# Half-length rotary chunks, values for two head pairs in one pass, and a direct weight conversion

**Profiler page.** The page is one execution under the profiler, slowest core; times in us unless marked ns, Lnnn a source line. Parts: engine busy times, 40 slices in busy tenths (PEclk is TensorE's granted clock), DMA queues, the critical chain, the costliest instruction groups (busy, mean ns, idle before and its releaser), DMA issues.

```text
span 4324.8 us, 41040 instructions; the slowest of 8 cores (4296.4 to 4324.8 us)
## 1 busy us (share of the span) xinstructions
PE 2944.6 (68%) x13952; PEld 1211.2 (28%) x13952; DVE 845.0 (20%) x1856; ACT 1437.5 (33%) x1219; POOL 124.7 (3%) x186
## 2 busy tenths in 40 slices
PE   1276666666676666676666665777777968687787
PEld 1132231231231231222322321333332424233332
DVE  3331131131221321321320411111011111111111
ACT  2206516426436336256156165111111111111111
POOL 0000000000010010010010000000000000000000
PEclk9977877868968878878778878888988989889899
DMA  4222021021020130120131000533343424343333
GB/s 112 71 37 34 5 43 24 13 41 19 17 44 11 20 47 5 25 47 0 25 69 22 20 0 16 119 104 121 94 136 98 140 93 136 100 132 104 121 116 108
DMA packets 229689, 269.11 MB, mean 62 GB/s; under 512 B 102736, under 2 KB 151888, under 8 KB 229232
## 3 DMA queue, kind: packets, MB, share of 16 engines
q1 hardware_dynamic: 136704, 218.18, 16.7%
q0 software_dynamic: 92784, 48.33, 7.4%
HBM read 241.25 MB, written 35.65 MB: 64 GB/s over the span
## 4 chain that ended last, share of the span: by engine, by line
PE 44%; ACT 24%; DMA 12%; DVE 8%; issue 8%; SPq 3%; ACTq 0%; DVEq 0%; POOL 0%; POOLq 0%
ACT SCR L556 11%; PE S L536 9%; ACT SCR L570 8%; PE S L811 8%; PE S L823 7%; DMA SCR<-wsc 6%; PE C L426 4%; PE C L611 3%; DMA SCR<-SCR 3%; SPq L99 3%; PE S L792 3%; PE S L764 2%; PE S L881 2%; DMA SCR<-x 2%; ACT rct L464 1%
## 5 line engine op out<-in xcount | busy, mean ns | idle before, releaser
L536 PE MATMUL S<-SCR 64*128 64x512 bf16 (+3 forms) x2304 | 448.4, 437 | 509.4 <-ACT SCR L556 256.7
L611 PE MATMUL C<-SCR 128*128 128x512 bf16 (+3 forms) x2304 | 644.4, 420 | 113.8 <-DVE SCR L585 61.3
L556 ACT ACTIVATE SCR<-S 128x3072 bf16<-128x3072 f32 x224 | 611.6, 2730 | 308.3 <-PE S L536 308.3
L570 ACT ACTIVATE SCR<-S 128x1536 bf16<-128x1536 f32 (+3 forms) x320 | 381.3, 1194 | 797.2 <-PE S L536 787.5
L811 PE MATMUL S<-xnT,SCR 128*128 128x512 bf16 x1536 | 381.3, 393 | 11.7 <-DMA SCR<-wsc 10.2
L376 PE MATMUL S<-xnT,SCR 128*128 128x512 bf16 x1024 | 279.8, 437 | 133.5 <-DVE SCR L384 132.4
L823 PE MATMUL S<-xnT,SCR 128*128 128x512 bf16 x1536 | 365.6, 381 | 0.0
L833 ACT ACTIVATE xnT<-S 128x512 bf16<-128x512 f32 x192 | 114.6, 597 | 741.5 <-PE S L811 741.5
L536 PEld LDWEIGHTS S<-SCR 64*128 64x128 bf16 x2304 | 128.9, 102 | 828.9 <-issue 792.0
L611 PEld LDWEIGHTS C<-SCR 128*128 128x128 bf16 x2304 | 208.3, 107 | 520.5 <-issue 406.0
L585 DVE TENSOR_TENSOR SCR<-SCR,tri_s 128x128 bf16<-128x128 bf16 x512 | 81.2, 220 | 1149.5 <-ACT SCR L570 1149.1
(11 more groups left out here) (74 smaller groups left out, 1657.6 us busy)
## 6 DMA issues: line engine op xcount, KB each, us to landing
SCR<-wsc SPq DMA_DIRECT2D x384, 256.0 KB, 3.1
SCR<-wsc SPq DMA_DIRECT2D x384, 128.0 KB, 2.1
wsc<-SCR POOLq DMA_DIRECT2D x72, 256.0 KB, 2.3
ctxT<-x SPq DMA_DIRECT2D x32, 512.0 KB, 4.2
SCR<-SCR SPq DMA_DIRECT2D x256, 64.0 KB, 2.0
SCR<-x SPq DMA_DIRECT2D x32, 512.0 KB, 5.4
out<-SCR SPq DMA_DIRECT2D x32, 512.0 KB, 2.9
SCR<-wg_l POOLq DMA_DIRECT2D x24, 256.0 KB, 4.4
```

The lines of the kernel that those rows point to most:

```text
L536: S_=Sreg, i_=it, kl=klo: te.matmul(S_[0:128, o:o + w_], Kg[kl:kl + 64, j * 128:(j + 1) * 128], Qg[kl:kl + 64, i_ * 512 + r_: i_ * 512 + r ...
L556: etok = E("act", lambda sc, P_=Pb: sc.activation(P_[:, 0:3072], S6.ap()[:, 0:3072], AF.Exp, scale=0.125), after=(specs[0][9], specs[1][9] ...
L570: etok = E("act", lambda sc, w_=wexp, h_=h2, P_=Pb: sc.activation(P_[:, h_ * 1536: h_ * 1536 + w_], S6.ap()[:, h_ * 1536: h_ * 1536 + w_], ...
L611: sp=(is_diag and kk == len(grp) - 1): te.matmul(C_.ap()[0:128, r_:r_ + w_], Vt[:, j * 130 + v_: j * 130 + v_ + 128], P_[:, h_ * 1536 + o: ...
```

**Starting point.**

| quantity | value |
| --- | --- |
| median time of 3 runs | 4340.45 us |
| the profiled execution's own time | 4327.82 us |
| its span, slowest core | 4324.8 us |
| spans of the eight cores | 4296.4 to 4324.8 us |
| TensorE matmul busy | 2944.6 us (68%) |
| VectorE busy | 845.0 us (20%) |
| ScalarE busy | 1437.5 us (33%) |
| GpSimd busy | 124.7 us (3%) |
| mean granted TensorE clock, slowest core | 0.846 of full speed |
| chain that ended last, by engine | PE 44%, ACT 24%, DMA 12%, DVE 8%, issue 8%, SPq 3% |
| value matmuls (L426) | 2048, 218.7 us busy |
| query and key matmuls (L376) | 1024, 279.8 us busy, idle before them 133.5 us, 132.4 us of it until DVE L384 |
| staging of the converted weights (pool queue) | 72 loads and 72 stores of 256 KB |

**Reference program.**

```python
# x is (8, 4096, 1024) float32, D_MODEL 1024, 16 heads of 64, HIDDEN 3072
xn = _layernorm(x, axis=-1)
q = _apply_rope(split_heads(xn @ Wq.T + bq))
k = _apply_rope(split_heads(xn @ Wk.T + bk))
v = split_heads(xn @ Wv.T + bv)
scores = where(causal, q @ k.T / sqrt(64), -inf)
s = merge_heads(softmax(scores) @ v) @ Wo.T + bo
h = silu(xn @ wg.T) * (xn @ wu.T)      # wg, wu, wd = int32 / 127
g = silu(h @ wd.T)
return x + s * g
```

**Patch.** The change has three parts. CH goes from 1024 to 512, so the rotary step has eight chunks for the queries and eight for the keys of a group, and the buffers of its intermediates are half as long. The values are computed in even groups only, for that group and the next one: the matmuls have 256 columns, two copies take the result to two value tiles, and `wv_sl` holds the weights of two groups. The pieces of the feed-forward weights go from int32 in DRAM to bf16 in DRAM in one transfer each, with neither the SBUF buffer nor a wait. The row of value biases moves to another tensor.

```diff
-    CH = min(1024, S)
+    CH = min(512, S)
     NCH = S // CH
...
+        bvs = rct.ap()[0:1, 1024:2048]
...
-        Vt = SCR.ap()[:, 2 * S:2 * S + VT_COLS + VT_PAD]
-        base = 2 * S + VT_COLS + VT_PAD
+        VT_HALF = VT_COLS + VT_PAD
+        Vt2 = [SCR.ap()[:, 2 * S + h * VT_HALF: 2 * S + (h + 1) * VT_HALF]
+               for h in range(2)]
...
-        wv_sl = SCR.ap()[:, base + 11264:base + 12288]
-        stg = [SCR.ap()[:, base + 12288: base + 13312] for i in range(2)]
+        wv_sl = SCR.ap()[:, base + 9728:base + 11776]
...
         def qkv_v(g):
             for jt in range(nJT):
-                reg = (C0 if jt % 2 == 0 else C1).ap()[:, 0:128]
+                reg = (C0 if jt % 2 == 0 else C1).ap()[:, 0:256]
                 bank = b_C[jt % 2]
                 for dc in range(NDC):
                     E("pe", lambda te, j=jt, d=dc, r=reg: te.matmul(
                         r[:, :], xnT.ap()[:, d * S + j * 128: d * S + j * 128 + 128],
-                        wv_sl[:, d * 128:(d + 1) * 128],
+                        wv_sl[:, d * 256:(d + 1) * 256],
...
-                    r[:, :], onesr.ap()[:, :], bvs[:, g_ * 128:(g_ + 1) * 128],
+                    r[:, :], onesr.ap()[:, :], bvs[:, g_ * 128:(g_ + 2) * 128],
...
-                et = E("dve", lambda v, d_=dstv, s_=srcv: v.tensor_copy(
-                    d_[:, :, 0:64], s_[:, :, :]),
-                    after=(mmt,) + b_Vt.wr(), signal=True)
+                et = E("dve", lambda v, d_=dst0, s_=srcv: v.tensor_copy(
+                    d_[:, :, 0:64], s_[:, 0, :, :]),
+                    after=(mmt,) + b_Vt2[0].wr(), signal=True)
                 bank.addr(et)
-                b_Vt.addw(et)
+                b_Vt2[0].addw(et)
+                et = E("dve", lambda v, d_=dst1, s_=srcv: v.tensor_copy(
+                    d_[:, :, 0:64], s_[:, 1, :, :]),
+                    after=(mmt,) + b_Vt2[1].wr(), signal=True)
+                bank.addr(et)
+                b_Vt2[1].addw(et)
...
-                c1 = DMA("pool", cv_s, dst, src, after=b_stg[sl].wr())
-                b_stg[sl].setw(c1)
-                c2 = DMA("pool", sc_s, wsc[tt, hc], stg[sl], after=b_stg[sl].rd())
-                b_stg[sl].addr(c2)
+                dstp = (wsc[tt, hc].rearrange("p (a c) -> p a c", a=NDC, c=128)
+                        if tt < 2 else wsc[tt, hc])
+                DMA("pool", sc_s, dstp, srcp)
...
             qkv_qk(g, "q")
             qkv_qk(g, "k")
-            qkv_v(g)
+            if g % 2 == 0:
+                qkv_v(g)
```

More of the change, by code:

```diff
@@ L177, in build_program @@
         VT_PAD = 64
-        Vt = SCR.ap()[:, 2 * S:2 * S + VT_COLS + VT_PAD]
-        base = 2 * S + VT_COLS + VT_PAD
+        VT_HALF = VT_COLS + VT_PAD
+        Vt2 = [SCR.ap()[:, 2 * S + h * VT_HALF: 2 * S + (h + 1) * VT_HALF]
+               for h in range(2)]
+        Vt2f = SCR.ap()[:, 2 * S: 2 * S + 2 * VT_HALF]
+        base = 2 * S + 2 * VT_HALF
         rsc_a = SCR.ap()[:, base:base + CH]
-        rsc_b = SCR.ap()[:, base + 1024:base + 1024 + CH]
-        t1b = SCR.ap()[:, base + 2048:base + 2048 + CH]
-        Pslot = [SCR.ap()[:, base + 3072 + i * 3072: base + 3072 + (i + 1) * 3072]
+        rsc_b = SCR.ap()[:, base + 512:base + 512 + CH]
+        t1b = SCR.ap()[:, base + 1024:base + 1024 + CH]
+        Pslot = [SCR.ap()[:, base + 1536 + i * 3072: base + 1536 + (i + 1) * 3072]
                  for i in range(2)]
-        wq_sl = SCR.ap()[:, base + 9216:base + 10240]
-        wk_sl = SCR.ap()[:, base + 10240:base + 11264]
-        wv_sl = SCR.ap()[:, base + 11264:base + 12288]
-        stg = [SCR.ap()[:, base + 12288: base + 13312] for i in range(2)]
-        free0 = base + 13312
-        bvs = SCR.ap()[0:1, free0:free0 + 1024]
-        assert free0 + 1024 <= 28672, "SCR overflow (P1)"
+        wq_sl = SCR.ap()[:, base + 7680:base + 8704]
+        wk_sl = SCR.ap()[:, base + 8704:base + 9728]
+        wv_sl = SCR.ap()[:, base + 9728:base + 11776]
+        assert base + 11776 <= 28672, "SCR overflow (P1)"
         xsl = [ctxT.ap()[:, i * 2048:(i + 1) * 2048].bitcast(F32) for i in range(3)]
@@ L239, in build_program @@
         b_xnT, b_ctxT = B(), B()
-        b_Qg, b_Kg, b_Vt = B(), B(), B()
+        b_Qg, b_Kg = B(), B()
+        b_Vt2 = [B(), B()]
         b_rsa, b_rsb, b_t1 = B(), B(), B()
@@ L245, in build_program @@
         b_xnb0 = [B(), B()]
-        _bstg = B()
-        b_stg = [_bstg, _bstg]
         b_ln, b_lnag, b_lnsq = B(), B(), B()
@@ L278, in build_program @@
         eps_tok = E("pool", lambda g: g.memset(epsv.ap()[:, :], 1e-5), signal=True)
[L279 to L283, removed]
+        vt3h = [Vt2[h][:, 0:VT_COLS].rearrange("p (t c) -> p t c", t=nJT, c=130)
+                for h in range(2)]
+        E("pool", lambda g: g.memset(Vt2[0][:, VT_COLS:VT_HALF], 0.0), signal=True)
+        E("pool", lambda g: g.memset(Vt2[1][:, VT_COLS:VT_HALF], 0.0), signal=True)
+        E("pool", lambda g: g.memset(vt3h[0][:, :, 64:65], 1.0), signal=True)
+        E("pool", lambda g: g.memset(vt3h[0][:, :, 129:130], 1.0), signal=True)
+        E("pool", lambda g: g.memset(vt3h[1][:, :, 64:65], 1.0), signal=True)
+        mem_tok = E("pool", lambda g: g.memset(vt3h[1][:, :, 129:130], 1.0), signal=True)
+        b_Vt2[0].addw(mem_tok)
+        b_Vt2[1].addw(mem_tok)
         rr = lambda ap: ap.rearrange("a p c -> p a c")
@@ L289, in build_program @@
         b_wk.setw(t)
-        t = DMA("pool", wvs_s, wv_sl.rearrange("p (a c) -> p a c", a=NDC, c=128), rr(wv_l[0]))
+        wv4 = wv_sl.rearrange("p (a b c) -> p a b c", a=NDC, b=2, c=128)
+        t = DMA("pool", wvs_s, wv4[:, :, 0, :], rr(wv_l[0]))
         b_wv.setw(t)
+        t = DMA("pool", wvs_s, wv4[:, :, 1, :], rr(wv_l[1]))
+        b_wv.addw(t)
         p0ps = [S6_bf[:, 0:1024], S6_bf[:, 1024:2048]]
@@ L437, in qkv_v @@
                 b_wv.addr(mmt)
-                dstv = vt3[:, jt, :].rearrange("p (b c) -> p b c", b=2, c=65)
-                srcv = reg.rearrange("p (b c) -> p b c", b=2, c=64)
-                et = E("dve", lambda v, d_=dstv, s_=srcv: v.tensor_copy(
-                    d_[:, :, 0:64], s_[:, :, :]),
-                    after=(mmt,) + b_Vt.wr(), signal=True)
-                bank.addr(et)
-                b_Vt.addw(et)
+                dst0 = Vt2[0][:, jt * 130: jt * 130 + 130].rearrange(
+                    "p (b c) -> p b c", b=2, c=65)
+                dst1 = Vt2[1][:, jt * 130: jt * 130 + 130].rearrange(
+                    "p (b c) -> p b c", b=2, c=65)
+                srcv = reg.rearrange("p (h b c) -> p h b c", h=2, b=2, c=64)
+                et = E("dve", lambda v, d_=dst0, s_=srcv: v.tensor_copy(
+                    d_[:, :, 0:64], s_[:, 0, :, :]),
+                    after=(mmt,) + b_Vt2[0].wr(), signal=True)
+                bank.addr(et)
+                b_Vt2[0].addw(et)
[4 more added lines that the diff above has]
+                b_Vt2[1].addw(et)
         sgrp = [0]
@@ L491, in attention @@
         def attention(g):
+            b_Vt = b_Vt2[g % 2]
+            Vt = Vt2[g % 2]
             for it in range(nIT):
@@ L638, in emit_conversions @@
                 if tt == 0:
-                    src = wg_l[hc].rearrange("a p c -> p a c")
+                    srcp = wg_l[hc].rearrange("a p c -> p a c")
                 elif tt == 1:
-                    src = wu_l[hc].rearrange("a p c -> p a c")
+                    srcp = wu_l[hc].rearrange("a p c -> p a c")
                 else:
-                    src = wd_l[hc]
-                dst = (stg[sl].rearrange("p (a c) -> p a c", a=NDC, c=128)
-                       if tt < 2 else stg[sl])
-                c1 = DMA("pool", cv_s, dst, src, after=b_stg[sl].wr())
-                b_stg[sl].setw(c1)
-                c2 = DMA("pool", sc_s, wsc[tt, hc], stg[sl], after=b_stg[sl].rd())
-                b_stg[sl].addr(c2)
+                    srcp = wd_l[hc]
+                dstp = (wsc[tt, hc].rearrange("p (a c) -> p a c", a=NDC, c=128)
+                        if tt < 2 else wsc[tt, hc])
+                DMA("pool", sc_s, dstp, srcp)
         for g in range(NG):
@@ L661, in build_program @@
                     b_Kg.addr(tk0)
-                tv0 = early_dump("Vt0", Vt, [128, VT_COLS], BF16)
+                tv0 = early_dump("Vt0", Vt2[0][:, 0:VT_COLS], [128, VT_COLS], BF16)
                 if tv0 is not None:
-                    b_Vt.addr(tv0)
+                    b_Vt2[0].addr(tv0)
             ptoks = None
@@ L670, in build_program @@
                          rr(wk_l[g + 1]), after=b_wk.wr())
-                tv = DMA("pool", wvs_s, wv_sl.rearrange("p (a c) -> p a c", a=NDC, c=128),
-                         rr(wv_l[g + 1]), after=b_wv.wr())
-                ptoks = (tq, tk, tv)
+                ptoks = [tq, tk]
+                if g % 2 == 1:
+                    tv = DMA("pool", wvs_s, wv4[:, :, 0, :], rr(wv_l[g + 1]),
+                             after=b_wv.wr())
+                    tv2 = DMA("pool", wvs_s, wv4[:, :, 1, :], rr(wv_l[g + 2]),
```

(6 more changed lines are left out.)

**Estimate beforehand.** The prediction took a serial chain through the rotary step's single buffers to set the pace of the projection stages, with neither TensorE nor VectorE full. It summed 4340 + 265 - 60 to about 4545 us and predicted 4540 us, range 4470 to 4590 us.

**After the run.** Slower: a run takes 5.9% more time than it did.

The changed kernel takes 4584.37 us, the median of ten runs (4577.04 to 4676.61), and the kernel before 4338.81 us on the same chips. The ratio is 1.0592, with a 95% interval of 1.057 to 1.0615. Of the 4340.45 us before, that is 257 us more, or 4597 us, where the forecast had 200 us more (4540 us, at most 4590 us). All ratios in this document, and the times that are compared with each other, leave out executions in which the cores of one die ran at a lower clock.

What follows compares the result with a forecast made beforehand.

Steps and rivals of the forecast that it cites:

- the rotary chunk cut from 1024 to 512 columns: Query and key projections: a half-length chunk takes about 5.6 us, 11.2 us in place of 7.07 us; 64 long chunks add about 265 us.
- the round trip of the swap: Rotary step: the four transfers' round trip is mostly latency, about 4.0 us per half-length chunk, and is paid twice as often.
- The step that failed: Feed-forward weight conversions: they leave GpSimd's waits and the SBUF staging but run under the attention; counted as nothing.
- The gain on the values: Value projections: four vanished stages save 91 to 150 us, 256-column tiles give back 33 to 93 us; net gain about 60 us.
- A wide tile: Value projections kept in four groups: a tile with 256 columns takes about 1.9 us at the lower clock or 0.97 us at the higher.
- the term put at nothing: Feed-forward weight conversions, said to run under the attention, which issues no transfers of its own; nothing counted.
- the other two: The remaining terms of the sum: plus 265 us for the halved rotary chunk and minus 60 us for the values.
- The strongest way to the other side: Rotary swaps land in 3.0 us, not 4.07 us: chain adds 136 us, values gain 90 us, about 4385 us; within 2%: 0.05.

**Why the prediction was right in its direction and short in its size.**

**The main cause is the rotary chunk cut from 1024 to 512 columns, worth 271 us, and this was foreseen.** The rotary step has one buffer for each intermediate, so a chunk is a chain: bias add, a swap by four SBUF-to-SBUF transfers, two more VectorE operations. Halving it leaves VectorE's wait for the swap as it was (3.28 us before, 3.40 us after; the transfers took a median of 2.0 us to land with 64 KB and 1.8 us with 32 KB) and doubles the number of waits from 64 to 128. The kernel before with nothing but the short chunk took 4590.5 us against 4319.75 us (ratio 1.0623), and the changed kernel with the long chunk put back took 4312.74 us in place of 4584.37 us. Both say 271 to 272 us. The forecast had 265 us, from 5.6 us for a short chunk; it takes 5.74 us, since each of the last two steps takes 0.53 us and not 0.45 us (VectorE's operation on 512 columns takes 0.42 us, where half of 0.69 us would be 0.35 us). The forecast called the round trip of the swap mostly latency, which it is for the chunk; but about half of it is the issuing of four transfers one after another on SyncE's queue (the first starts at 296.80 us and the last is out at 299.21 us, for a wait that ends at 300.61 us). No run changed their number. The Trainium skill, page "DMA: Bandwidth & Descriptors", section "Anatomy of one DMA — SWDGE (gpsimd) path", gives a transfer a fixed part of about 2.0 us beside its bytes. It states it for transfers issued by GpSimd; the swaps are issued by SyncE, and for them this trace shows the same kind of thing, 0.2 us saved by half the bytes.

**The step that failed is that the conversions of the feed-forward weights cost nothing because they run under the attention; they and the value loads, issued too early, cost 53 to 61 us.** They began ahead of it. In the kernel before, the load of the next value weights stood ahead of them in GpSimd's queue and waited for the last value matmul (until 307.56 us in group 0, where the last rotary step was over at 273 us), and each piece also waited for the staging buffer. The change took both waits away: in even groups no value load is issued, in odd ones it waits for value matmuls of the group before, which are long done. What still held the queue was the last key matmul, and that comes before the last swap of the keys. So nine conversions (eighteen in group 6, in 8.64 us of issues, since group 7 has no weight load to hold its own back) went out at once. They and the swap filled the DMA engines for some 16 us (share 1.17, TensorE idle), and VectorE waited 11.3 to 21.3 us for the last swap in seven groups of the slowest core, where 3.4 us is normal (14.73 us in group 0). With the conversions and the value loads made to wait for the last rotary add, the kernel took 4523.59 us, 61 us less; the ratios to the kernel before (1.0592 and 1.047) say 53 us, and the waits for swaps, in the mean of the cores, 58 us. The same direct conversions put alone into the kernel before showed no cost (ratio 1.0011, interval 0.9996 to 1.0026), so it is their place and not their kind. With one conversion under way at a time, but started just as early, the kernel took 4542.73 us, so most of it is the backlog. The Trainium skill, same page, section "Issuing engines are not separate DMA queues", says that transfers started by the sync and the gpsimd engine run on the same 16 DMA engines and interleave. The trace agrees: VectorE waited 14.73 us, not 3.40 us, for the four 32 KB transfers of a swap on SyncE's queue while conversions from GpSimd's queue were under way.

**The gain on the values was foreseen well: 60 us forecast, about 67 us measured.** No run made this part of the change alone, but two runs bracket it: the kernel before with the short chunk alone (4590.5 us) and the changed kernel with the conversions and the value loads held back (4523.59 us) have the same swap waits (447 and 445 us in the mean of the cores), and the direct conversions, which only the second has, cost 0.1% by themselves, at most 0.3%. The difference is 67 us (66 us by the ratios), and the value stages took 230.0 and 159.9 us in their profiles. The four stages that vanished had taken 115.2 us there (forecast 91 to 150 us), and the four that stayed went from 114.8 to 159.9 us, so they gave back 45 us (forecast 33 to 93 us). The profiles of the two kernels of the change make the gain look larger, 246.1 us to 160.2 us, or 86 us; but the narrow stages took 230.0, 239.7 and 246.1 us in three profiles of kernels that have them, where the wide ones took 158.3 to 160.7 us in five. Luck has a part in the agreement, as two errors go opposite ways. A wide tile costs more than forecast (1.19 us at the higher clock and 2.12 us at the lower, in place of 0.97 and 1.9 us). But the wide stages ran at the higher clock nearly throughout (39.4 to 40.7 us in the changed kernel, where 32 tiles at 1.19 us are 38.1 us; a granted clock of 0.92 in group 0), and the narrow ones often didn't (0.55 in group 0 of the kernel before). Why the clock was higher stays open.

**The sum.** The ratios to the kernel before give each part, on 4340.45 us: 270 us for the short chunk (1.0623), minus 66 us for the values (1.0623 to 1.047), plus 53 us for the late last swap (1.047 to 1.0592), together 257 us. The forecast had 265, minus 60 and 0 us, together 205 us. So the term put at nothing is what it fell short by; the other two were off by 5 and 6 us, in opposite directions. The intervals of these ratios reach up to 0.5%, some 20 us, to either side, so the parts are no sharper than that; for the late last swap the 58 us of waits stand beside the 53 us. The attention took the same time in both (1761.4 and 1761.2 us).

**The strongest way to the other side did not come.** It needed the smaller swaps to land in 3.0 us in place of 4.07 us from the end of the bias add. They took 3.93 us in an ordinary chunk of group 0 (296.68 to 300.61), only 0.14 us less than before.

**What to carry to other kernels.**

Where a stage is a chain through single buffers with a transfer in it, a smaller piece pays the whole latency of the transfer again; look at the wait ahead of the operation that reads the transfer, not at the bytes, and at how many transfers are issued in a row for it. Before a wait is taken out of a queue, ask what else stood behind it: a transfer that needs no wait of its own may still need one so that it doesn't go out ahead of a short one on the critical path. Tie background transfers to the end of the last short exchange that the engines wait for, and estimate the cost of contention from all cores, not from the slowest one, which is the one that it hit hardest.

**What the runs showed of the hardware that was not expected.**

With one conversion (256 KB of bf16) under way at a time, the next one went out after 4.6 to 6.0 us in group 0, while in the bursts of the changed kernel the median from issue to landing is 16.2 us for the pieces of the first weight matrix. Three weight loads of 256 KB ahead of a swap were enough to raise its wait from 3.4 us to 7.2 to 7.8 us on the slowest core. The query and key matmuls of 512 columns took 437 ns each in the kernel before and 558 ns in the changed one, in which TensorE was idle ahead of them for 308.3 us in place of 133.5 us; in group 0 the granted clock of that stage was 0.83 before and 0.65 after. The narrow value stage with the same instructions took 34.5 us at a granted clock of 0.55 and 26.5 us at 0.79 in two groups of one execution of the kernel before, as the stretches of groups 0 and 1 below show (columns: stretch and its length; busy us and count of TensorE matmuls, TensorE weight loads, VectorE, ScalarE and GpSimd; granted clock, DMA share, GB/s); a stage that is full for TensorE can therefore differ by 8 us from group to group with the same code.

```profile
273.00:307.50 34.50, 34.03 (x278) 25.01 (x278) 9.46 (x33) 0.00 (x0) 0.00 (x0) 0.55 0.00 1
586.50:613.00 26.50, 25.96 (x277) 19.43 (x278) 9.44 (x33) 0.00 (x0) 0.00 (x0) 0.79 0.01 2
```
